# Linear attention with six dummy matmuls fewer between its units

**Profile.** How to read it: one execution, slowest core, us unless ns; L and a number is a source line. 1 busy time by engine, 2 the same in 40 slices (tenths; PEclk the granted TensorE clock), 3 DMA queues, 4 the chain that set the end, 5 groups by cost and what they waited for, 6 DMA issues and landing times. The chain is left out here.

```text
span 321.5 us, 6785 instructions; the slowest of 8 cores (318.7 to 321.5 us)
## 1 busy us (share of the span) xinstructions
PE 300.3 (93%) x2704; PEld 161.0 (50%) x2704; DVE 212.5 (66%) x489; ACT 206.3 (64%) x371; POOL 99.5 (31%) x147
## 2 busy tenths in 40 slices
PE   4899988999999999899998997999999998899996
PEld 3638743332233354577784754433233354477775
DVE  6596584698887044985665565389888325687555
ACT  2185122768988828999853220568888854999890
POOL 6135236689884012221122042301000001121211
PEclk9997999999999999999999999999999999999999
DMA  4329800000000000000000000000000000000001
GB/s 118 48 33 243 271 0 2 2 0 2 0 3 0 2 2 1 0 2 2 2 2 1 0 4 2 0 2 0 0 3 2 0 3 0 2 2 0 2 3 33
DMA packets 11666, 6.39 MB, mean 20 GB/s; under 512 B 3146, under 2 KB 10612, under 8 KB 11636
## 3 DMA queue, kind: packets, MB, share of 16 engines
q1 hardware_dynamic: 11636, 5.97, 7.3%
HBM read 5.70 MB, written 0.26 MB: 19 GB/s over the span
## 5 line engine op out<-in xcount | busy, mean ns | idle before, releaser
L1070 DVE TENSOR_REDUCE s_mx<-s_raw 128x2 f32<-128x1024 f32 x64 | 75.5, 1220 | 12.5 <-PE s_raw L1226 12.1
L1150 ACT ACTIVATE s_prob<-s_low 128x512 f32<-128x512 f32 x128 | 67.2, 604 | 6.9 <-PE s_low L1259 6.4
L1458 DVE TENSOR_TENSOR e_h_lo<-e_h_full,e_h_hi 128x512 bf16<-128x512 f32 x48 | 32.7, 691 | 27.7 <-ACT e_h_full L1561 27.6
L1554 ACT ACTIVATE e_h_hi<-e_hid,m_b 128x512 bf16<-128x512 f32 x64 | 47.5, 742 | 4.0 <-PE e_hid L1580 2.5
L1561 ACT ACTIVATE e_h_full<-e_hid,m_b 128x512 f32<-128x512 f32 x64 | 47.5, 742 | 0.0
L1594 PE MATMUL e_yps<-m_w_hi,e_h_hi 128*128 128x128 bf16 x232 | 41.5, 219 | 1.0 <-POOL e_h_lo L1639 1.0
L1596 PE MATMUL e_yps<-m_w_hi,e_h_lo 128*128 128x128 bf16 x232 | 41.5, 219 | 0.0
L1595 PE MATMUL e_yps<-m_w_lo,e_h_hi 128*128 128x128 bf16 x232 | 41.5, 219 | 0.0
L1639 POOL TENSOR_TENSOR e_h_lo<-e_h_full,e_h_hi 128x512 bf16<-128x512 f32 x16 | 18.6, 1160 | 69.7 <-ACT e_h_full L1561 69.7
L1259 PE MATMUL s_low<-s_q,s_k 32*128 32x512 bf16 x128 | 38.0, 380 | 1.5 <-ACT s_q L1140 1.4
L1279 PE MATMUL s_av<-s_prob,m_v_wide 128*32 128x256 f32 x448 | 35.7, 390 | 0.2
(11 more groups left out here) (372 smaller groups left out, 547.6 us busy)
## 6 DMA issues: line engine op xcount, KB each, us to landing
w_raw<-in_L_ffn_W SPq DMA_DIRECT2D x16, 256.0 KB, 6.0
m_x<-in_L_attn_x SPq DMA_DIRECT2D x1, 256.0 KB, 3.4
mx_phases<-in_L_attn_pos_phases SPq DMA_DIRECT2D x1, 256.0 KB, 4.0
out_x<-m_x SPq DMA_DIRECT2D x1, 256.0 KB, 2.4
m_w_g<-in_L_attn_Wg SPq DMA_DIRECT2D x1, 128.0 KB, 3.4
mx_w_raw<-in_L_ffn_weight SPq DMA_DIRECT2D x1, 64.0 KB, 3.2
m_w_pv<-in_L_attn_Wpv SPq DMA_DIRECT2D x1, 64.0 KB, 3.6
m_w_mk<-in_L_attn_Wk SPq DMA_DIRECT2D x1, 64.0 KB, 3.1
```

Of the source, the lines that this page charges most:

```text
L1070: dve.tensor_reduce(mx[:, i, h:h + 2], raw[raw_turn(m) % 2][:, :, :], AX.X, ALU.max, negate=True)\
L1150: act.activation(prob[:, prob_slot(g, i) + first + place, :], low[low_turn(m, place) % 3][:, :], ACT.Exp)\
L1458: dve.tensor_tensor(h_lo[:, e % SETS, c, :], h_full[:, c, :], h_hi[:, e % SETS, c, :], ALU.subtract)\
L1554: act.activation(h_hi[:, e % SETS, c, :], hid[n % 4][:, :], ACT.Gelu_apprx_tanh, bias=m.b1[:, e, c:c + 1])
```

**Starting point.**

| | before |
|---|---|
| time, median | 324.1 us |
| profiled execution: its own time | 323.69 us |
| profiled execution: span of the slowest core (core 4) | 321.5 us |
| PE busy | 300.3 us (93%) |
| VectorE busy | 212.5 us (66%) |
| ScalarE busy | 206.3 us (64%) |
| GpSimd busy | 99.5 us (31%) |
| 180 to 200 us, the units of the linear attention and the start of the next phase: PE busy | 18.58 of 20.00 us |

**Reference program.**

```python
x = x + _L1_attn_ref(_layernorm(x, axis=-1), L1_attn_Wq, L1_attn_Wv, L1_attn_q_norm_w, L1_attn_v_norm_w)
...
B, L, D = X.shape                     # here L = 512, D = 128
H, d = q_norm_w.shape                 # 16 heads of 8
K = X.reshape(B, L, H, d)
Q = rms_norm_multihead((X @ Wq.T).reshape(B, L, H, d), q_norm_w)
V = rms_norm_multihead((X @ Wv.T).reshape(B, L, H, d), v_norm_w)
W = jnp.cumsum(jnp.einsum('blhd,blhe->blhde', K, V), axis=1)
out = jnp.einsum('blhd,blhde->blhe', Q, W).reshape(B, L, D)
```

**Modification.** Six dummy matmuls of TensorE go: two of the three ahead of `sum_state`, the one ahead of the scores of unit 6 and of unit 7, the one ahead of `results(3)`, and one of the two ahead of the last transpose. The wait that stood ahead of the one in front of `results(3)` goes too; it kept that dummy from overwriting scores of unit 6 that were still to be masked. All else, also the dummies of the other phases, stays.

```diff
-            def scores(n, fill=0):
+            def scores(n):
 ...
                     pe.wait_ge(plain_done.sem, plain_done.at(BY_POOL.index(n - 2) + 1))
-                keep_busy(fill, score[n % 2][:, 0, :])
                 for tokens in CHUNKS:
 ...
             scores(0)
             sums(QUERY)
             scores(1)
-            keep_busy(3, av)
+            keep_busy(1, av)
             sum_state()
             scores(2)
             scores(3)
 ...
             keep_busy(2, score[1][:, 0, :])
             results(0)
             scores(5)
-            scores(6, 1)
+            scores(6)
             results(1)
             turn_results(0)
-            scores(7, 1)
+            scores(7)
             results(2)
             turn_results(1)
-            pe.wait_ge(mask_done.sem, mask_done.at(SHARE.index(6) + 1))
-            keep_busy(1, score[0][:, 0, :])
             results(3)
             turn_results(2)
-            keep_busy(2, score[0][:, 0, :])
+            keep_busy(1, score[0][:, 0, :])
             turn_results(3)
```

**Outcome.** Change in run time: +0.27%.

| | before | after |
|---|---|---|
| time, median | 323.38 us | 324.42 us |
| ratio of the times, 95% interval | | 1.0027 (1.0016 to 1.0037) |
| profiled execution: its own time | 323.69 us | 324.76 us |
| span of the slowest core | 321.5 us (core 4) | 322.6 us (core 1) |
| PE busy | 300.3 us | 300.4 us |

What follows compares the result with a forecast made beforehand. TensorE in program order was taken to set the pace, with hand-overs to ScalarE and VectorE close behind. Savings of 0.4, 0.2, 0.05, 0.05 and nothing sum to 0.7 us, from 324.1 to 323.4 us, range 321.9 to 325.1.

Steps and rivals of the forecast that it cites:

- the pair ahead of the sums: Ahead of the state sums, behind the ready normalised values: two fewer dummies save about 0.4 us, and everything behind follows.
- the dummy ahead of unit 7: Ahead of the scores of unit 7: stands alone on the path, with no wait behind it, 0.2 us saved.
- those ahead of unit 6: Dummy ahead of the scores of unit 6: hides behind ScalarE's copy ending at 189.61, so 0.05 us saved.
- of the last results: Dummy ahead of `results(3)`: hides behind a copy ending at 194.38, so 0.05 us saved.
- the last: Dummy ahead of the last transpose: worth nothing, because VectorE comes to the last store without idle time.
- pass through unchanged: Next phase, beginning when the last stores end: should carry the 0.7 us gain through unchanged.
- The step that failed: At the cuts: opened gaps of 0.2 to 0.3 us are smaller than the 1.05 us the full clock survives.
- The rival: Around these units, thinner small matmuls let the clock fall once: 1.6 us lost against 0.7 won, 325.0 us; no separate chance.
- The 1.6 us: TensorE's work lost to some 3.2 us at the lower clock level, estimated from the mean clock of 0.995.

**Why the prediction missed the sign.**

The prediction was 323.4 us from the 324.1 us then known, no change to speak of with a gain of 0.7 us in it, and a range of 321.9 to 325.1 us. Measured were 324.42 us against 323.38 (22 executions of each): inside the range and within 2%, but on the other side, slower by 0.27% (0.16 to 0.37%).

**The main cause.** The two dummy matmuls cut ahead of the state sums had held TensorE at its full clock. Without them the granted clock falls to the lower level within those sums, on 120 of 168 cores; each fall costs 1.6 us, and the six cuts save 0.65 us. The slowest of eight cores is what is timed, and in all 21 executions that the ratio counts the slowest core had a mean clock of 0.989 or lower, so one of these falls. With only this pair cut the kernel was slower by a ratio of 1.0033, with the clock falling on 45 of 64 cores; with the pair put back and the other four cuts made the ratio was 0.9991 and no core of 88 fell. With a mere wait in the pair's place, which starts the sums as late as before, 70 of 80 fell, and with the pair put one unit earlier none of 80: the pair's work held the clock, not the delay that it made.

**The gain, term by term: right.** The prediction gave 0.4 us for the pair ahead of the sums, 0.2 for the dummy ahead of unit 7, 0.05 each for those ahead of unit 6 and of the last results, nothing for the last. Measured: 0.43, 0.21, 0.00, 0.00 and 0.02. The later dummies were hidden behind ScalarE's copy or VectorE's stores, as said. And 123.4 us from the phase's end to the program's end before and after show that gain and loss pass through unchanged.

**The step that failed: "the gaps that the cuts open are 0.2 to 0.3 us each, smaller than the 1.05 us at the next phase's start, which the full clock survives".** It took idle time for what decides over the clock, and asked only how long the new gaps are. The later cuts did open gaps of 0.29 and 0.20 us, and the clock stayed at full there. Ahead of the sums none is shown on five of the seven cores that fell: PE was busy for the whole of each microsecond. On the two others the trace has 0.25 us, where it lacks the record of the dummy matmul. With two dummies ahead of the sums the clock still fell on 18 of 64 cores, and the trace of one of them has no idle time there either. What had changed was the work ahead of the sums: from the square sums of the values on, five of the 128x512 matmuls stand there before the change (two ahead of the scores of unit 0, three ahead of the state sums), and three after it. TensorE's own small products around them count as busy in the profile all the same, so its busy share was no evidence for the clock.

**The rival had the right price and was left out of the sum.** It was named as the strongest way to the other side: one fall, 1.6 us lost against 0.7 won, net 0.9 us. The stretch from the normalised values to the next phase grew from 17.69 to 18.6 us on the cores that fell, just that, and the time by 0.9 us by the ratio. The 1.6 us came from the mean clock of 0.995 in the profile before, that is from half of the time at the lower level. Measured on cores with and without a fall in one and the same kernel, it is right: that stretch took 18.85 against 17.24 us with two dummies ahead of the sums, and 18.97 against 17.37 with the pair between their halves. The prediction gave it no chance of its own.

**Levels and idle time.** The Trainium skill's page "TensorE: Matmul & The Clock Gate", in the section "The HAM clock gate (the 'warmup' mystery)", has TensorE at one of two levels, 1.2 or 2.4 GHz, and the traces agree (0.50 and 1.00 granted). The Trainium skill, in that page's section "HAM oscillation — how this bites in real kernels", puts the danger in long idle gaps of the engine; the measurement differs here, as the clock fell with PE busy 1.00 of 1.00 us and, on any core, at most 0.25 us idle ahead of the sums in the changed kernel.

**What stays open.** Which cores fall in one execution and which escape was not settled. They are no scatter in time: in the profiled execution of the change all seven falls began 1.6 to 2.6 us after the start of the normalised values, in those of the other kernels 1.6 to 2.9 us after it. What exactly the chip counts as work was not tried either: no run varied the shape of the dummies. And only the wait left PE really idle ahead of the sums, so what idle time adds to the falls is not known.

**What to carry to other kernels.**

A dummy matmul has two prices: its own time, to be read from the wait behind it, and what it holds up, which shows only in the granted clock. Before cutting some, price one fall from the clock row (here 1.6 us), and where that exceeds the gain, cut them place by place and look at the granted clock of every core each time: here the four cuts among the later units left the clock alone, the pair ahead of the sums did not. In this kernel the dummies held the clock when they ran before the stretch at risk, next to it or one unit earlier; between its halves they did not.

**What the runs showed of the hardware.**

- A fall needs no idle time: with PE busy throughout, the clock went to 0.50 for about 3.4 us. It can come twice on end (7 us, a stretch of 20.41 us against 17.51).
- It differs from core to core and from execution to execution, and how often it comes depends on the work ahead: with three dummies ahead of the sums 0 of 168 cores (both places taken together), with two 18 of 64, with one 165 of 232, with one and an idle 0.4 us 70 of 80. No row of the kernel before shows how little was to spare.
- The early fall in the fourth to sixth slice, which nearly every core has in all kernels, costs the same 1.7 us of clock but not the same time. Before the change the two cores on which it came at 28 us reached the normalised values at 180.3 us; the six on which it came at 41 to 47 us did so at 177.6 to 179.9. That spread decides which core is the slowest, and is larger than what the change won or lost.
